# Expert rows as fp32 by ordinary loads with transposes on TensorE, token-wise mixing, one buffer per group, zero matmuls in gaps

## What was changed

Rows are scattered as they are, fp32, from the normalised tile; an ordinary load fetches up to four slots, and a new stage N transposes them on TensorE, copies the high halves to fp16 (ACT) and subtracts for the low halves (DVE). The attention scores of the second layer use one product matrix Wq.T @ Wq, folded into the keys, in place of a projection of the queries. The last block makes r and its product by token, so that its last transposes fall away; k and r are separate stages. The layer norm's small steps go from four on GpSimd to one there (the power) and two on DVE. Products, x and second-layer tensors have one buffer per slot or group, gathered rows four, mixing inputs four. The subtraction from the expert weights goes from DVE to GpSimd, in eight pieces. Matmuls of zeros stand ahead of the first stage and between early ones (Z). All lists of stages are reordered.

```diff
+XT = 4
+XTS = tuple((n + XT - 1) // XT for n in SLOTS)
+XTB = tuple(sum(XTS[:c]) for c in range(NCH + 1))
 XBB = 4
-XBUF = 8
 XSBUF = 4
-GBUF = 6
+GBUF = MAXS
...
+X4B = 4
+KDVE = 0
+GGB = 2 * TILES
+PE_FILL = 10
...
+    F_ctx.0 Z4.0 W_qkv.0 Z4.0 F_k.0 Z3.0 F_v.0 Z7.0 F_T.0 Z2.0 F_q.0 W_sq.0 F_ctx.1 S0.0 F_k.1 Z3.0 F_ctx.2 Z2.0
...
-    xs_dram = [nc.dram_tensor(f"xs_slots{r}", (MAXS * P, 2 * D), F16).ap() for r in range(XREG)]
+    xs_dram = [nc.dram_tensor(f"xs_slots{r}", (MAXS * P, D), F32).ap() for r in range(XREG)]
...
+        gb = w1_nat[:, 0:2 * GBUF, :].rearrange("p (b j) d -> p b (j d)", b=GBUF)
...
-        xs = sb("xs", [P, XSBUF, TILES, 2, D], F16)
...
-        xB = sb("xB", [P, GROUPS, TILES, D])
+        xB = xall
...
-        xsT = sb("xsT", [P, XBUF, 2, P], F16)
+        xsn = sb("xsn", [P, MAXS, D])
+        xsT = sb("xsT", [P, 2, 2, XT, P], F16)
         th = sb("th", [P, 2, HID])
-        gb = sb("gb", [P, GBUF, HID])
-        gg = sb("gg", [P, 2, TOPK, HID])
+        gg = sb("gg", [P, GGB, TOPK, HID])
         wg = sb("wg", [P, 2, HID])
...
+        x2 = xB
...
+        xncT = kk[:, :, 0, :]
...
+        x3 = x1
+        x4p = sb("x4p", [P, X4B, BPG, SEQ + 1])
...
+        xout = x3
...
-                    use, b = slot_use(i, n, XBUF)
-
-                    wait(sp, h_ps, BEFORE[i] + n + 1 - XBUF)
-                    sp.dma_start_transpose(xsT[:, b, :, :], xs_dram[i % XREG][bass.ts(n, P), :]).then_inc(slot_in[b], 16)
+                    k = min(XT, SLOTS[i] - n * XT)
+
+                    wait(sp, xT_ps, (XTB[i - 1] + n + 1) if i else 0)
+                    sp.dma_start(xsn[:, bass.ds(n * XT, k), :],
+                                 xs_dram[i % XREG][bass.ds(n * XT * P, k * P), :].rearrange("(j p) d -> p j d", p=P)
...
-                    sp.dma_start(gs_dram[i][bass.ts(n, P), :], gb[:, b, :]).then_inc(slot_out[b], 16)
+                    sp.dma_start(gs_dram[i][bass.ts(n, P), :], gb[:, n, :]).then_inc(stored, 16)
...
+                    pool.tensor_tensor(mv[ln][:, w, RSTD], vare[ln][:, w], mhalf[:, 0:some], ALU.pow).then_inc(ln_rstd[ln], 1)
+                if name == "A":
+                    pool.wait_ge(ld_w1, 16)
+                    rows = slice(n * W1CH // 8, (n + 1) * W1CH // 8)
+                    pool.tensor_tensor(w1_nat[:, rows, 0:D - 1], w1_nat[:, rows, 0:D - 1],
+                                      spread(w1_nat[:, rows, D - 1:D], 2, D - 1), ALU.subtract).then_inc(w1_sub, 1)
...
-                    pool.wait_ge(xs_lo, at(i, 1, 1))
...
-                        xs[:, i % XSBUF, t, :, :].rearrange("p h d -> p (h d)"), None).then_inc(scattered[i % XSBUF], 16)
...
+                        xn["B"][:, i % XSBUF, t, :], None).then_inc(scattered[i % XSBUF], 16)
...
-                        gg[:, t % 2, k, :], None, gs_dram[c][:, :],
...
+                        gg[:, (i * TILES + t) % GGB, k, :], None, gs_dram[c][:, :],
+                        bass.IndirectOffsetOnAxis(ap=dest[:, c, k, u:u + 1], axis=0)).then_inc(gathered[(i * TILES + t) % GGB], 16)
...
+                    act.activation(wA[:, :], ps[:, SC + 1, 0:P], ACT.Copy)
...
-                if name == "B_hi":
-                    act.wait_ge(xn_sb["B"], at(i, TILES, TILES))
-
-
-                    wait(act, scattered[i % XSBUF], at(i // XSBUF, 16 * TOPK * TILES, 0))
-                    act.activation(xs[:, i % XSBUF, :, 0, :], xn["B"][:, :, :], ACT.Copy).then_inc(xs_hi, 1)
+                if name == "N":
+                    k = min(XT, SLOTS[i] - n * XT)
+                    u = XTB[i] + n
+                    act.wait_ge(xT_ps, u + 1)
+
+                    wait(act, h_ps, BEFORE[i] + (n - 1) * XT if n >= 2 else (min(BEFORE[i], BEFORE[i - 1] + (XTS[i - 1] + n - 1) * XT) if i else 0))
+                    act.activation(xsT[:, u % 2, 0, 0:k, :], ps[:, X_BANK[i], 0:k * P], ACT.Copy).then_inc(xT_hi, 1)
...
-                if name == "C_q":
-                    act.wait_ge(q1_ps, at(i, 1, 1))
-                    act.activation(q1[:, i % 2, :], cb[:, 0:TOK], ACT.Copy).then_inc(q1_sb, 1)
...
+                        done = dve.bn_aggr(mv[ln][:, u, MEAN:VAR + 1], stats[ln][:, u, :])
+                    done.then_inc(own["agF" if ln == "F" else "ln" + ln], 1)
+
+                def scaled(ln, w):
+                    dve.tensor_reduce(nmr[ln][:, w], mv[ln][:, w, RSTD:MEAN + 1], AX.X, ALU.mult).then_inc(nmr_sb[ln], 1)
...
+                if name == "N":
+                    k = min(XT, SLOTS[i] - n * XT)
+                    u = XTB[i] + n
+                    dve.wait_ge(xT_hi, u + 1)
+                    dve.tensor_tensor(xsT[:, u % 2, 1, 0:k, :], ps[:, X_BANK[i], 0:k * P].rearrange("p (j s) -> p j s", s=P),
+                                      xsT[:, u % 2, 0, 0:k, :], ALU.subtract).then_inc(xT_lo, 1)
...
-                    wait(dve, slot_out[b], 16 * use)
-                    dve.scalar_tensor_tensor(gb[:, b, :], th[:, j % 2, :], 1.0, ps[:, HB + j % 2, 0:HID],
+                    if n == 0:
+                        wait(dve, stored, 16 * BEFORE[i])
+                    dve.scalar_tensor_tensor(gb[:, n, :], th[:, j % 2, :], 1.0, ps[:, HB + j % 2, 0:HID],
...
-                    dve.wait_ge(uT_ps, at(i, 1, 1))
-
-                    wait(dve, out_done[i % 2], 16 * (i // 2))
-                    dve.scalar_tensor_tensor(xout[:, i % 2, :, :], cb[:, 0:TOK].rearrange("p (n d) -> p n d", d=D),
-                                             0.5, x3[:, i % 2, :, :], ALU.mult, ALU.add).then_inc(xo_sb, 1)
+                    dve.wait_ge(u_sb, at(i, 1, 1))
+
+                    dve.scalar_tensor_tensor(xout[:, i, :, :], uu[:, i % 2, :].rearrange("p (n d) -> p n d", d=D),
+                                             0.5, x3[:, i, :, :], ALU.mult, ALU.add).then_inc(xo_sb, 1)
...
+            pe.wait_ge(zeroed, 1)
+            for _ in range(PE_FILL):
+                pe.matmul(ps[:, HB, 0:P], zero[:, :], zero[:, :], start=True, stop=True)
...
+                if name == "Z":
+                    for _ in range(n):
+                        pe.matmul(ps[:, L1, 0:P], zero[:, :], zero[:, :], start=True, stop=True)
...
+                    pe.matmul(ps[:, SC + 1, 0:P], w_nat[:, WQ1, :], w_nat[:, WQ1, :], start=True, stop=True)
...
-                    pe.matmul(f0[:, TOK:2 * TOK], wT[:, WQ1, :], ctxT[:, i % 2, :], start=True,
+                    pe.matmul(f0[:, TOK:2 * TOK], wA[:, :], ctxT[:, i % 2, :], start=True,
...
+                if name == "N":
+                    bank = X_BANK[i]
+                    after_turn(pe, C_TURNS[bank], f"N{n}.{i}", marks)
+                    pe.wait_ge(slot_in[n], 16 * sum(k > n for k in XTS[:i + 1]))
+                    for j in range(min(XT, SLOTS[i] - n * XT)):
+                        done = pe.transpose(ps[:, bank, bass.ts(j, P)], xsn[:, n * XT + j, :], ident[:, :])
+                    done.then_inc(xT_ps, 1)
...
-                    pe.matmul(o, xsT[:, b, 0, :], hi, start=True, stop=False)
-                    pe.matmul(o, xsT[:, b, 0, :], lo, start=False, stop=False)
-                    pe.matmul(o, xsT[:, b, 1, :], hi, start=False, stop=True).then_inc(h_ps, 1)
+                    pe.wait_ge(xT_lo, u + 1)
+                    pe.matmul(o, xsT[:, u % 2, 0, b, :], hi, start=True, stop=False)
+                    pe.matmul(o, xsT[:, u % 2, 0, b, :], lo, start=False, stop=False)
+                    pe.matmul(o, xsT[:, u % 2, 1, b, :], hi, start=False, stop=True).then_inc(h_ps, 1)
...
-                    pe.matmul(cb[:, 0:TOK], wT[:, WQ1, :], xncT[:, i % 2, :], start=True, stop=True).then_inc(q1_ps, 1)
...
-                        done = pe.matmul(cb[:, bass.ts(t, P)], q1[:, i % 2, bass.ts(t, P)], kk[:, i, 1, bass.ts(t, P)],
+                        done = pe.matmul(cb[:, bass.ts(t, P)], xncT[:, i, bass.ts(t, P)], kk[:, i, 1, bass.ts(t, P)],
...
-                    for r, o in ((1, cb[:, 0:TOK]), (0, cb[:, TOK:2 * TOK])):
-                        pe.matmul(o, wmix[:, r, 0, :], x4p[:, i % 2, :, 0:SEQ], start=True, stop=False)
-                        done = pe.matmul(o, wmix[:, r, 1, :], x4p[:, i % 2, :, 1:SEQ + 1], start=False, stop=True)
-                    done.then_inc(kr_ps, 1)
+                    wait(pe, u_sb, at(i - 1, 1, 0))
...
+                    pe.matmul(cb[:, 0:TOK], wmix[:, 1, 0, :], x4p[:, i % X4B, :, 0:SEQ], start=True, stop=False)
+                    pe.matmul(cb[:, 0:TOK], wmix[:, 1, 1, :], x4p[:, i % X4B, :, 1:SEQ + 1], start=False,
+                              stop=True).then_inc(k_ps, 1)
...
+                if name == "C_r":
+                    pe.wait_ge(x4_sb, at(i, 1, 1))
+
+                    wait(pe, u_sb, at(i - 1, 1, 0))
+                    for t in range(TILES):
+                        for late in range(2):
+                            for b in range(2):
+                                done = pe.matmul(cb[SEQ * b:SEQ * b + SEQ, TOK + t * P:TOK + (t + 1) * P],
```

(65 more changed lines are left out.)

346 lines of the change are left out of this document (164 added, 182 removed).

## What the kernel has to compute

```python
# all fp32; D = 128
x = x + attention16(ln(x), ctx; Wq, Wk, Wv) @ Wo.T + bo      # 16 heads of 8, softmax over 64 positions
g = softmax(ln(x) @ Wg.T); take the best 2 of 8 experts, weights normalised to sum 1
h = ln(x) @ W1[e].T + b1[e]; a, b = split(h)                 # 2 x 256
x = x + sum_e w_e * ((a * sigmoid(b)) @ Wo.T + bo)
q = ln(x) @ Wq.T; k = v = ctx @ Wq.T                         # one head, causal
x = x + softmax(mask(q @ k.T / sqrt(D))) @ v
y = ln(x); yp = y shifted by one token
r = sigmoid((mu_r*y + (1-mu_r)*yp) @ W_r); k = relu((mu_k*y + (1-mu_k)*yp) @ W_k)**2
x = x + r * (k @ W_v)
```

## Where the time went without the edit

| | before |
|---|---|
| median of 3 executions | 264.51 us (263.32 to 266.09) |
| the profiled execution | 263.26 us, span 261.5 us |
| PE busy | 209.9 us (80%), 1599 instructions |
| DVE busy | 157.5 us (60%), 550 instructions |
| ACT busy | 155.4 us (59%), 422 instructions |
| POOL busy | 156.9 us (60%), 250 instructions |
| DMA | 39886 packets, 25.63 MB; 18056 of them under 512 B |
| chain that ended last | PE 65%, issue 11%, ACT 7%, DVE 6%, DMA 6%, POOL 2% |

### Profiler output for the unedited kernel

How to read it: one execution, slowest core, us unless ns; L and a number is a source line. 1 busy time by engine, 2 the same in 40 slices (tenths; PEclk the granted TensorE clock), 3 DMA queues, 4 the chain that set the end, 5 groups by cost and what they waited for, 6 DMA issues and landing times.

```text
span 261.5 us, 5784 instructions
## 1 busy us (share of the span) xinstructions
PE 209.9 (80%) x1599; PEld 139.1 (53%) x1599; DVE 157.5 (60%) x550; ACT 155.4 (59%) x422; POOL 156.9 (60%) x250
## 2 busy tenths in 40 slices
PE   2698989798798999979586978679859887887673
PEld 1445666476565666535265644445436665665441
DVE  2216887998786847787465475675616855644411
ACT  3429677888675866734463575555735766756431
POOL 6797287496757776357774577868523567641110
PEclk9999999999997979979996699999979999999979
DMA  5899700000001112334744356744583503300001
GB/s 162 200 291 298 198 6 0 3 0 3 1 13 51 43 41 53 110 83 112 223 129 107 90 152 170 200 155 110 104 244 97 162 27 96 98 11 14 0 21 40
DMA packets 39886, 25.63 MB, mean 98 GB/s; under 512 B 18056, under 2 KB 37296, under 8 KB 39856
## 3 DMA queue, kind: packets, MB, share of 16 engines
q1 hardware_dynamic: 34544, 17.66, 24.0%
q0 software_dynamic: 2560, 6.30, 9.2%
q10 hardware_dynamic: 2752, 1.31, 1.7%
HBM read 9.20 MB, written 12.58 MB: 83 GB/s over the span
## 4 chain that ended last, share of the span: by engine, by line
PE 65%; issue 11%; ACT 7%; DVE 6%; DMA 6%; POOL 2%; SPq 1%; ACTq 1%; POOLq 0%; DVEq 0%
PE ps L1141 7%; PE ps L1121 6%; PE ps L1130 5%; PE ps L1041 4%; PE ps L1193 4%; PE ps L1256 3%; DMA xsT<-xs_slots 3%; PE ps L1195 3%; PE ps L1194 3%; PE ps L1257 3%; PE ps L1098 2%; PE ps L1207 2%; PE ps L1263 2%; PE ps L1106 2%; ACT vx L631 2%
## 5 line engine op out<-in xcount | busy, mean ns | idle before, releaser
L536 POOL TENSOR_TENSOR kbd<-kk,headmask 128x512 f32<-128x512 f32 x32 | 40.1, 1274 | 15.2 <-ACT kk L615 15.2
L565 POOL DMA_INDIRECT gg<-gs_slots,dest x32 | 31.9, 997 | 17.0 <-issue 8.9
L552 POOL DMA_INDIRECT xs_slots<-xs,dest x32 | 31.5, 983 | 16.1 <-issue 9.4
L670 ACT ACTIVATE th<-ps 128x256 f32<-128x256 f32 x53 | 20.2, 382 | 28.9 <-PE ps L1195 28.1
L958 DVE SCALAR_TENSOR_TENSOR gb<-th,ps 128x256 f32<-128x256 f32 x53 | 21.5, 413 | 21.4 <-ACT th L670 11.1
L1193 PE MATMUL ps<-w,xsT 128*128 x53 | 21.7, 410 | 14.1 <-DVE gb L958 6.6
L795 DVE TENSOR_REDUCE mx<-ps 128x8 f32<-128x512 f32 x32 | 21.1, 680 | 13.6 <-PE ps L1121 13.5
L642 ACT ACTIVATE pT<-ps 128x512 f32<-128x512 f32 x32 | 19.1, 596 | 9.6 <-PE ps L1130 9.3
L1194 PE MATMUL ps<-w,xsT 128*128 x53 | 21.6, 408 | 0.0
L1195 PE MATMUL ps<-w,xsT 128*128 x53 | 21.6, 408 | 0.0
L1130 PE MATMUL ps<-ident,prob 128*128 128x128 f32 x128 | 21.2, 291 | 0.5 <-ACT pT L642 0.2
(11 more groups left out here) (198 smaller groups left out, 497.6 us busy)
## 6 DMA issues: line engine op xcount, KB each, us to landing
gs_slots<-gb SPq DMA_DIRECT2D x53, 128.0 KB, 2.1
xs_slots<-zero SPq DMA_DIRECT2D x2, 1216.0 KB, 8.6
xall<-in_x SPq DMA_DIRECT2D x8, 128.0 KB, 2.9
call<-in_ctx SPq DMA_DIRECT2D x8, 128.0 KB, 3.2
out_x<-xout ACTq DMA_DIRECT2D x8, 128.0 KB, 1.9
xsT<-xs_slots SPq DMA_TRANSPOSE x53, 2.6
xs_slots<-xs,dest POOLq DMA_INDIRECT x32, 2.3
gg<-gs_slots,dest POOLq DMA_INDIRECT x32
```

Of the source, the lines that this page charges most:

```text
L536: pool.tensor_tensor(kbd[:, i % 2, n, :, :], spread(kk[:, i, 0, bass.ts(n, SEQ)].unsqueeze(1), 1, HPR), headmask[:, :, :], ALU.mult).then_ ...
L552: pool.indirect_dma_start(xs_dram[c % XREG][:, :], bass.IndirectOffsetOnAxis(ap=dest[:, c, k, u:u + 1], axis=0), xs[:, i % XSBUF, t, :, :] ...
L565: pool.indirect_dma_start(gg[:, t % 2, k, :], None, gs_dram[c][:, :], bass.IndirectOffsetOnAxis(ap=dest[:, c, k, u:u + 1], axis=0)).then_i ...
```

## On the chip

Run time went down by 9.8%.

| | before | after |
|---|---|---|
| median | 264.44 us (263.32 to 266.09) | 238.62 us (237.86 to 239.11) |
| the profiled execution, its span | 261.5 us | 235.8 us |
| PE busy | 209.9 us (80%) | 207.8 us (88%) |
| DVE busy | 157.5 us (60%) | 165.4 us (70%) |
| ACT busy | 155.4 us (59%) | 156.8 us (67%) |

The ratio of after to before is 0.9017, with a 95% interval of 0.8963 to 0.907.

A forecast was written before the change was run, and what follows sets the result against it. The prediction took a chain of waits across engines and DMA, with no engine full from 90 us on, as the bound; gains of 3.8, about 3, about 2, 5 and about 3 made 17 us, 264.5 - 17 = 247.5 us, between 233 and 261.

The forecast's parts named there:

- the view that waits are what counts: From 90 us on no engine is full; a chain hopping between TensorE, its evicting engines, GpSimd's indirect transfers and DMA sets the end.
- Its other work is not even: On TensorE, the added blocks cost 6.2 us and the dropped second-layer products and transposes save 7.1 us, so it is even.
- Store of a product: Before the vector engine's expert product: a store of an earlier product holds its buffer; one on the chain, 3.8 us gained.
- other slot waits: At the expert slots: further waits on the chain, for a store or a transpose, gone; about 3 us gained.
- Fetch, nothing for a chunk's first slot: At a chunk's start: ordinary load, transpose, copy and subtraction hardly shorter than the 4.84 us DMA transpose; nothing counted.
- Strongest way to a slower kernel: Before the expert products: copy and subtraction of 14 blocks not hidden, 24 us, giving 271.5 us; slower by over 1%: 0.06.
- Gathers running ahead: At GpSimd's gathers of expert rows: four buffers let them run ahead, about 3 us gained.
- Normalisation: In the layer norm: three small GpSimd steps gone, about 0.3 us net on 16 late passes, 5 us gained.
- Zeros at the start: At the kernel's start: zero matmuls gain nothing, since the clock is already granted in full there.
- Second layer: In the drain at the kernel's end: the query eviction and the final hop gone, about 2 us gained.

## Looking back

### Why the prediction was right, and which of its terms were not

The forecast was 247.5 us with a range of 233 to 261; the kernel went from 264.44 to 238.62 us. Direction and range held. So did, for the most part, the view that waits are what counts: TensorE is busy 209.9 us before and 207.8 after, 12.7 of them zeros, and idle 51.6 and 28.0. Its other work is not even, though, as the prediction had it: in the kernel without zeros TensorE is busy 201.0 us of 236.7, so 8.9 of the 24.8 us by which that span is shorter than before are busy time. The gain was sized at 17 us and is 25.8, and its terms are right in sum more than one by one, so that the sum comes as near as it does partly by luck. The clock is not the cause: the kernel before took 261.4 us in an execution with a mean granted clock of 0.963, and the changed kernel 237.9 us at the same.

The main cause is that rows reach the experts and come back sooner, with a new order of stages behind that uses it. The last gather of expert rows starts at 226.4 us before and at 208.2 after, 18.2 of the 25.7 us by which the span shrank; the rest, 7.5 us, is the stretch from there to the end, 35.1 us before and 27.6 after. Two runs part them.

- With zeros, buffers, normalisation and fetch undone together (and SyncE's list with the fetch), but the second layer's arithmetic, its buffers and the other lists kept, the kernel took 257.4 us, 18.7 above the changed one. Its last gather started at 228.5 us and its last stretch was 28.4 us: the first part of the gain was gone and the second was not.
- With the second layer's old arithmetic in the changed kernel it took 257.7 us. Its last gather started at 214.0 us and its last stretch was 41.9 us: 14.3 of the 20.1 us by which the span grew lie behind the experts.

So the feeding of the experts carries the first part, the second layer's arithmetic together with its order the second. Both runs use lists made for the whole change, which can make an undone part look dearer than it was: their losses, 18.7 and 19.1 us, come to 37.8 where both together gave 25.8. The new lists alone, with all else as before, were not run.

Term by term:

- Store of a product, 3.8 us, and other slot waits, 3 us. The vector engine's wait of 9.0 us for stores is gone from the rows, but the step "a buffer per slot removes that wait" is only half of it. With six product buffers and the new fetch no row names such a wait either; with nineteen and the old fetch there is none; in the four kernels with six and the old fetch it is 6.5 to 11.9 us. Either part of the change removes it. With six product buffers and two gather buffers the kernel took 245.8 us, with the two gather buffers alone 239.6; the ratios, 0.9226 and 0.9033, differ by 5 us. That is near the size, but by what wait the six buffers cost it isn't shown, and at like clock (0.954 and 0.955) the two took 242.5 and 242.0 us.
- Fetch, nothing for a chunk's first slot. Held: from the last scatter to the first product of the last chunk it was 6.6 us and is 7.9. The row given for it, a DMA transpose of 4.84 us on the chain, was misread: that was the eighth slot of the last chunk, which SyncE's list had behind a store. For later slots the gain was there: with the old fetch and the old SyncE list put back, expert products wait 7.2 us in all for DMA transposes and the kernel takes 241.0 to 250.0 us.
- Strongest way to a slower kernel, 14 blocks of 1.72 us in front of the expert products. One block on the chain took 1.95 us (0.64, 0.61 and 0.70), as four transposes last 0.64 us and not 0.44. But the blocks do not stand in front of the products one after the other: the products wait 4.6 us for the new subtraction in all.
- Gathers running ahead, 3 us. Not borne out in the changed kernel: two buffers in place of four cost nothing that can be told (239.6 us), though GpSimd's wait for their consumer rose from 0.8 to 10.6 us. In the kernel before, four buffers alone took 261.8 us against 265.2, but 3.2 us of that lead were there at the last scores, before any gather.
- Normalisation, 0.3 us on each of 16 passes, 5 us. Missed: with the old steps the kernel took 238.65 us, the same. Whether two vector steps and two changes of engine cost what the three small GpSimd steps did, or nothing waited for either, the runs don't say.
- Zeros at the start, nothing. Missed: without them the kernel took 241.3 us, 2.7 more by the medians and 0.9 more by the profiled executions. The step that failed is the reason given, that the clock is granted in full there. The profile's row says 1.00, but the first scores take 1084 ns without zeros and 615 ns with them, and fp32 transposes take 421 and 272 ns; 421 ns is what they take later in the kernel before where the row gives 0.50, the lower level, 1.2 GHz, against 2.4 for the upper. Without zeros TensorE had been busy for 4.4 of its first 10 us and 7.2 of the next; with them for 8.9 and 9.6. The Trainium skill, TensorE: Matmul & The Clock Gate, in "What's actually happening", gives 1.2 GHz as the rate after idling; by that rule, the trace agrees, 1084 against 615 ns. Its note in "Seeing it yourself" says not to trust clock events fully; the 1.00 here agrees with that.
- Second layer, "about 2" for the query eviction and the final hop. This is the term that was most undersized. It was counted as two hops at the end of one group. With the old arithmetic put into the new lists the kernel took 257.7 us, 19 more; TensorE was busy 10.7 us longer, and up to 7.9 us are its waits at the place where the old transposes were put. In the old lists the new arithmetic gave nothing (266.4 against 266.2 us, last stretch 37.6 us). So its worth lies with the order and the group buffers, which the prediction gave no term at all; how the 7.5 us divide among the three is not shown.

Everything but the second layer's arithmetic leaves 257.7 us, and everything but the expert feed leaves 257.4: each alone is worth some 7 us off 264, and both together 25.8. Adding terms one at a time, as the prediction did, cannot see that.

### What to carry to other kernels

In a kernel whose engines follow fixed lists, a shorter stage may pay only when the lists are made anew around it: undo a part in the changed kernel and add it to the old one, since the two answers can differ by most of the gain (19 us and nothing here). Size a chain of stages from when each stage last starts, and ask which feeds the next, instead of adding up waits: GpSimd's wait for gathered rows' consumer grew from 0.8 to 10.6 us, while the median grew by 0.9. Where the executions of one kernel spread by some us, see whether the profiled one is among the long ones before reading a gain from its trace. At the start of a kernel, compare a known matmul's duration early and late before believing the clock row.

### What the runs showed of the hardware

- The same 64x512 fp32 products took 1084 ns in the first 20 us without zeros ahead and 615 ns with them, at a recorded granted clock of 1.00 in both. The first 20 records of zeros took 429 ns each, the 50 after them, up to 20 us, 285. Later in the kernel before, at a recorded clock of 0.50 (140 to 148 us), fp32 transposes took 421 ns and an expert product up to 634; at 1.00 they take 272 and 379. The scores that ran at a recorded 0.50 (82 to 83.5 us) took 1057 to 1112 ns.
- In some kernels the time follows the mean granted clock: with the fetch put back, 241.0 us at 0.950, 244.4 at 0.937, 246.1 at 0.922 and 250.0 at 0.911. The kernel before followed it less closely: 264.5 us at 0.918, and 266.8 at 0.932.
- A gather or scatter of 128 rows holds GpSimd for about 0.96 us in every kernel here (medians of 948 to 962 ns), whatever the buffers.
